# Earlier requests for the last ternary weight chunks, and later places for the last four units, in an eight-core attention and ternary-FFN kernel

## The chip, the cores and the metric

The kernel runs on all 8 cores of one Trainium2 chip. Each core works alone on its own 1024 rows of the output; no core waits for another. The metric is the device time in microseconds of the slowest core. Engines are named as in the profile: PE is TensorE, DVE is VectorE, ACT is ScalarE, POOL is GpSimd, SP is SyncE.

## The reference

One layer on x of 8192 x 2048. The attention part is a layer norm, a projection to q, k and v, an RMS norm of q and k over all 2048 columns, a rotation of q and k by position (rope), causal attention with 16 heads of 128 and a window of 1024 positions, and a projection by Wo. The FFN part quantizes its input and its weight to three values and adds a random variation to the weight:

```python
x = x + attn(layernorm(x), Wqkv, q_norm_w, k_norm_w, Wo)
# ffn:  x_q = ternary(x, 0.33, 0.5);  w_q = ternary(weight, 0.2, 0.6)
#       out = einsum('bsd,od->bso', x_q, w_q + rram_variation)
x = x + ffn(layernorm(x), weight, rram_variation)
```

## The kernel before

**Stages.** A core takes 2048 tokens (its own 1024 and the 1024 before them). It norms and transposes them, projects V's first 512 columns (V0), then Q, then K, then V's other three blocks of 512 columns (V1, V2, V3), and then runs attention, Wo, the second norm and the FFN. The projections are 160 groups of 16 matmuls, numbered by `g`: V1 is groups 112 to 127, V2 is 128 to 143, V3 is 144 to 159. `pj_mm` counts the groups that PE has finished, `pj_free` the groups that ACT has copied out of PSUM (`v_evac`).

**Weights.** `BLOCKS` numbers the 512-column blocks of Wqkv: block 9 is V1, block 10 is V2, block 11 is V3. A block has one of two halves of the buffer RW (`wslot(b)`), and four quarters with a semaphore each (`w_in`); PE waits for quarter k just before the matmul d = 4k of the block's first group (`w_wait` in `v_group`). `w_load(b)` on GpSimd waits until the block two places earlier is used up (`pj_mm` at `BLOCKS[b - 2][2]`) and issues the four quarter loads. For block 10 each quarter has a wait of its own: `pj_mm` at 114, 117, 120 and 123.

**Ternary units.** The 2048 x 2048 ternary weight plus variation is prepared on DVE in 64 units of 128 x 512 (`ff_unit(u)`): two operations that make the three values from a weight chunk `fw(k)` and one that adds the variation chunk `fr(k)`. One pair of chunks serves two units (k = u // 2). Units 0 to 55 are done earlier. The last eight, 56 to 63, need chunks 28 to 31, which GpSimd loads (`ffl_load(k)`, two DMAs) into the two places in RC that hold K's cosine and sine in raw form until the tables are made; hence the wait `tab >= 12`. Chunks 30 and 31 take the places of 28 and 29 again, so chunk 30 is asked for once `ff_out` is 58. The results of four units lie in the second half of `stg` and go to HBM by `ffl_store(14)` and `ffl_store(15)`; unit 60 writes the place of unit 56 and waits, ahead of its third operation, until store 14 has landed (`ffl_spill[0]`). V3's first copy out of PSUM waits until all 64 units are done, and ACT's attention part waits for store 15.

**Order on DVE around the change.** After K's projection DVE makes the four K tables (`k_table`), then rotates K in 32 steps of four operations each (`rope(16 + k, ...)`, lines 890 to 895). `FF_LATE` says after which of the 32 rotations a late unit is done. Only after the 32nd rotation does DVE come to attention, where its first operation for score tile i is the row maximum (line 967, `s_max`).

**Order on PE around the change.** PE goes through V1, V2 and V3 without regard to the rotations. V3's last four groups (156 to 159) lie inside attention's start: after group 155 come the scores of tiles 0 and 1 (`s_last(0)`, `s_wide(0)`, `s_wide(1)`), then group 156, then, behind a wait for `s_max >= 1`, `s_last(2)`, `s_last(1)`, `s_wide(2)` and group 157, then `s_wide(3)` and group 158, then the scores of a further step and group 159, which waits for ACT's copy of group 158.

**GpSimd's queue** is one program in order: blocks 2 to 10 of weights, the wait for the tables, chunks 28 and 29, block 11, chunk 30, store 14, chunk 31, store 15, and then the scaling of the probabilities in attention. SP's queue in this stretch holds the stores of V1 and V2 to HBM; it isn't touched.

Of the kernel before, what the change touches and what calls it, by code (L numbers as in the profile page):

```python
# [32 lines left out]
NFF = 64  # L33
NFF_B = 44
NFF_K = 56
FF_LATE = {3: 56, 4: 57, 5: 58, 6: 59, 8: 60, 9: 61, 10: 62, 11: 63}


FF_AT = {}
# [22 lines left out]
def build_nc():  # L62
# [80 lines left out]
    def wslot(b):  # L143
        return RW[:, 8192 * (b % 2):8192 * (b % 2 + 1)]
# [7 lines left out]
    def vstg(n):  # L152
        return stg[:, 512 * (n % 4):512 * (n % 4 + 1)]
# [19 lines left out]
    def fw(k):  # L173
        if k < NFF_B // 2:
            return RB32[:, 12288 + 1024 * (k % 2):12288 + 1024 * (k % 2 + 1)]
        return RC32[:, 4096 + 1024 * (k % 2):4096 + 1024 * (k % 2 + 1)]

    def fr(k):
        if k < NFF_B // 2:
            return RB32[:, 14336 + 1024 * (k % 2):14336 + 1024 * (k % 2 + 1)]  # L180
        return RC32[:, 6144 + 1024 * (k % 2):6144 + 1024 * (k % 2 + 1)]
# [22 lines left out]
    def prob(n):  # L204
        if n % 4 == 2:
            return sqb[:, 0:1152]
        if n % 4 == 3:
            return stg[:, 2560:3712]
        return RW[:, 5888 + 1152 * (n % 4):5888 + 1152 * (n % 4 + 1)]
# [80 lines left out]
    with nc.Block() as block:  # L290
# [104 lines left out]

        @block.gpsimd
        def _(e):
            def w_load(b):
                c, g0, g1 = BLOCKS[b]
                if b >= 2:  # L400
                    e.wait_ge(pj_mm, BLOCKS[b - 2][2] + (6 if b == 9 else 0))
                for k in range(4):
                    if (6 <= b <= 8 and k) or b == 10:
                        e.wait_ge(pj_mm, BLOCKS[b - 2][2] + 3 * k + (2 if b == 10 else 0))
                    e.dma_start(out=wslot(b)[:, 2048 * k:2048 * (k + 1)],  # L405
                                in_=wqkv_d[c][:, 2048 * k:2048 * (k + 1)]).then_inc(w_in[b % 2][k], 16)

            w_load(0)
            for t in range(NT):
                if t == 10:  # L410
                    e.wait_ge(ln_out, 13)
                    w_load(1)
                e.wait_ge(pj_free, t + 1)
                e.dma_start(out=vhbm[0][:, 512 * t:512 * (t + 1)], in_=vstg(t)).then_inc(v0_spill[t % 4], 16)
            def ffl_load(k):
                c, i = divmod(k, 8)
                e.dma_start(out=fw(k), in_=wfT_d[c][:, 1024 * i:1024 * (i + 1)]).then_inc(fwl_in[k % 2], 16)
                e.dma_start(out=fr(k), in_=rrT_d[c][:, 1024 * i:1024 * (i + 1)]).then_inc(frl_in[k % 2], 16)

            def ffl_store(q):  # L420
                e.wait_ge(ff_out, 4 * q + 4)
                e.dma_start(out=ffhbm[q // 4][:, 2048 * (q % 4):2048 * (q % 4 + 1)],
                            in_=stg[:, 2048:4096]).then_inc(ffl_spill[q % 2], 16)

            for b in range(2, 11):
                w_load(b)

            e.wait_ge(tab, 12)
            ffl_load(28)
            ffl_load(29)  # L430
            w_load(11)
            e.wait_ge(ff_out, 58)
            ffl_load(30)
            ffl_store(14)
            ffl_load(31)
            ffl_store(15)
            def wo_load(c, k):
                e.dma_start(out=RB[:, WOB[c] + 2048 * k:WOB[c] + 2048 * (k + 1)],
                            in_=wo_d[c][:, 2048 * k:2048 * (k + 1)]).then_inc(wo_in[c], 16)


            for n in range(NSTEP):
                e.wait_ge(p_rcp, n + 1)
                e.tensor_scalar(out=prob(n), in0=prob(n), scalar1=rinv[:, n % 4:n % 4 + 1], scalar2=1.0, op0=ALU.mult,  # L444
                                op1=ALU.mult).then_inc(p_out, 1)
                if n >= 36 and n % 32 in (4, 8, 12, 16):
                    c = n // 32 - 1
                    e.wait_ge(s_mm, 32 * (c + 1))
                    wo_load(c, n % 32 // 4 - 1)
                if n in (106, 114, 122):  # L450
                    k = (n - 106) // 8
                    e.wait_ge(s_mm, 8 * (13 + k))
                    wo_load(3, k)
            e.wait_ge(s_mm, NSTEP)
            wo_load(3, 3)
# [364 lines left out]
        def _(e):  # L820
# [24 lines left out]
            def ff_unit(u):  # L845

                k, c = u // 2, slice(512 * (u % 2), 512 * (u % 2 + 1))
                late = u >= NFF_K
                t = sq.bitcast(BF16) if late else tmp
                if late:  # L850
                    e.wait_ge(fwl_in[k % 2], 16 * ((u - NFF_K) // 4 + 1))
                else:
                    e.wait_ge(fw_in[k % 2], 16 * (k // 2 + 1))
                if u >= 1:
                    e.wait_ge(ff_out, u)
                e.tensor_single_scalar(t[:, 0:512], fw(k)[:, c], 0.2, ALU.is_gt).then_inc(ff_gt, 1)
                e.wait_ge(ff_gt, u + 1)
                e.scalar_tensor_tensor(t[:, 512:1024], fw(k)[:, c], -0.2, t[:, 0:512], ALU.is_lt, ALU.subtract).then_inc(ff_lt, 1)
                if late:
                    e.wait_ge(frl_in[k % 2], 16 * ((u - NFF_K) // 4 + 1))  # L860
                else:
                    e.wait_ge(fr_in[k % 2], 16 * (k // 2 + 1))
                e.wait_ge(ff_lt, u + 1)
                if u == 0:
                    for i in range(4):
                        e.wait_ge(v0_spill[i], 16 * 4)
                if u == NFF_K:
                    e.wait_ge(ff_spill[1], 16 * 7)
                elif u == NFF_K + 4:
                    e.wait_ge(ffl_spill[0], 16)  # L870
                elif u % 4 == 0 and u >= 8:
                    e.wait_ge(ff_spill[u // 4 % 2], 16 * (u // 8))
                e.scalar_tensor_tensor(fo(u), fr(k)[:, c], 1.0 / 0.6, t[:, 512:1024], ALU.mult, ALU.subtract).then_inc(ff_out, 1)
# [14 lines left out]
            def rope(k, z, cosr, sinr, done):  # L888

                e.tensor_mul(tmp[64:128, :], z[0:64, :], sinr[0:64, :]).then_inc(rope_t, 1)  # L890
                e.tensor_mul(tmp[0:64, :], z[64:128, :], sinr[64:128, :]).then_inc(rope_t, 1)  # L891
                e.wait_ge(rope_t, 2 * k + 2)
                e.tensor_mul(z, z, cosr).then_inc(rope_m, 1)  # L893
                e.wait_ge(rope_m, k + 1)
                e.tensor_add(z, z, tmp[:]).then_inc(done, 1)
# [53 lines left out]
            for k in range(32):  # L949
# [7 lines left out]
                rope(16 + k, z, k_cos[:, c], k_sin[:, c], k_rope)  # L957
                if k in FF_LATE:
                    ff_unit(FF_LATE[k])

# [119 lines left out]
```

## Time and profile before

| what | us |
|---|---|
| time before, median of 3 runs (lowest, highest) | 1082.98 (1082.08, 1083.3) |
| span of the profiled execution, slowest core (core 4) | 1080.4 |
| spans of all eight cores | 1071.0 to 1080.4 |
| PE busy | 1013.9 (94%) |
| DVE busy | 731.9 (68%) |
| ACT busy | 438.0 (41%) |
| POOL busy | 204.2 (19%) |

The median lies 2.6 us above the span of the profiled execution. Times inside the trace count from the first instruction of the core in question. The busy shares are means over very different stages: in the projections PE is busy all the time and DVE has other work beside it, in attention PE and DVE are both nearly full. So a change in one stage is read from the waits of that stage.

### The profile page before, as it was taken

What the parts mean: (1) busy time and instruction counts of PE and PEld (TensorE: products, weight loads), DVE (VectorE), ACT (ScalarE), POOL (GpSimd) and SP (SyncE); (2) the same over time, 40 slices, a digit from 0 to 9 for tenths busy, and PEclk for the clock granted to TensorE, in tenths of its full rate; (3) what the DMA queues carried; (4) which work ended last, traced back from release to release, by engine and by line L of the source; (5) the groups of instructions that cost most, each with busy time, mean ns of one, the idle gap of its engine ahead of it and who ended that gap; (6) DMA issues with size and microseconds to landing.
All of it is one profiled execution on the core that took longest, in us unless ns stands there. A gap on an engine that the chain in (4) does not pass through costs nothing.

```text
span 1080.4 us, 19138 instructions; the slowest of 8 cores (1071.0 to 1080.4 us)
## 1 busy us (share of the span) xinstructions
PE 1013.9 (94%) x6284; PEld 536.5 (50%) x6284; DVE 731.9 (68%) x1222; ACT 438.0 (41%) x737; POOL 204.2 (19%) x222
## 2 busy tenths in 40 slices
PE   0899999999999999999999788888888999999998
PEld 0455444444444444444444376666667644444443
DVE  2783344488888764877688599999999576661221
ACT  1785333333333332311111499999999500000000
POOL 0012000000000000011000166766667400000000
PEclk9999999999999999999999899999999999999999
DMA  8986779854867859558400122554226282227222
GB/s 168 292 262 144 161 170 214 175 140 133 186 187 175 203 157 221 148 115 161 165 31 1 40 79 80 136 179 118 42 78 120 40 254 39 40 39 234 98 79 78
DMA packets 57380, 145.34 MB, mean 135 GB/s; under 512 B 21698, under 2 KB 25794, under 8 KB 53314
## 3 DMA queue, kind: packets, MB, share of 16 engines
q1 hardware_dynamic: 45858, 103.19, 30.9%
q0 software_dynamic: 11424, 40.90, 21.6%
q8 instruction: 55, 0.90, 0.3%
q14 instruction: 43, 0.35, 0.1%
HBM read 147.21 MB, written 26.21 MB: 161 GB/s over the span
## 4 chain that ended last, share of the span: by engine, by line
PE 67%; DVE 13%; DMA 7%; issue 6%; ACT 5%; DVEq 0%; POOL 0%; ACTq 0%; SPq 0%; POOLq 0%
PE ps L490 28%; PE ps L600 10%; PE ps L700 10%; PE ps L481 9%; DVE RW L967 5%; DMA RC<-rrT 3%; PE ps L561 3%; ACT sq L802 3%; PE ps L656 3%; PE ps L618 3%; DMA RW<-wqkv 2%; DVE RB L893 2%; DVE tmp L891 2%; DVE tmp L890 2%; DMA ffhbm<-stg 1%
## 5 line engine op out<-in xcount | busy, mean ns | idle before, releaser
L490 PE MATMUL ps<-RA,RW 128*128 128x512 bf16 x1536 | 332.2, 379 | 0.5 <-ACT sq L770 0.5
L490 PEld LDWEIGHTS ps<-RA,RW 128*128 128x128 bf16 x1536 | 150.2, 98 | 181.9 <-issue 1.0
L481 PE MATMUL ps<-RW,RA 128*128 128x512 bf16 x1024 | 228.8, 384 | 0.2 <-ACT RC L723 0.2
L967 DVE TENSOR_SCALAR_CACHE_REDUCE RW<-ps 128x1152 f32<-128x1152 f32 x128 | 173.0, 1352 | 15.5 <-PE ps L561 10.3
L481 PEld LDWEIGHTS ps<-RW,RA 128*128 128x128 bf16 x1024 | 100.6, 99 | 120.4 <-issue 6.2
L561 PE MATMUL ps<-RB,RC 128*128 128x512 bf16 (+1 forms) x384 | 90.8, 326 | 32.5 <-DVE RW L967 32.5
L911 DVE TENSOR_TENSOR ps<-ps,sq 128x512 f32<-128x512 f32 x90 | 62.6, 697 | 79.7 <-ACT sq L770 79.7
L600 PE MATMUL ps<-RB,RC 128*128 128x512 bf16 x512 | 111.2, 379 | 0.0
L767 ACT ACTIVATE RB<-ps,qkw_s 128x512 bf16<-128x512 f32 x64 | 44.0, 688 | 138.9 <-PE ps L490 136.0
L444 POOL TENSOR_SCALAR RW<-RW,rinv 128x1152 bf16<-128x1152 bf16 x64 | 78.1, 1229 | 107.2 <-DVE rinv L981 106.6
L405 POOL DMA_DIRECT2D RW<-wqkv x48 | 25.7, 546 | 371.8 <-PE ps L490 281.6
L802 ACT ACTIVATE RW<-RW,negm 128x1152 bf16<-128x1152 f32 x64 | 80.6, 1260 | 0.1
L600 PEld LDWEIGHTS ps<-RB,RC 128*128 128x128 bf16 x512 | 50.0, 98 | 59.6 <-issue 0.2
L1017 DVE SCALAR_TENSOR_TENSOR sq<-ps,RA 128x512 f32<-128x512 f32 x32 | 21.9, 691 | 82.8 <-PE ps L700 55.0
L723 ACT CAST stg<-ps 128x512 bf16<-128x512 f32 x48 | 28.1, 586 | 100.7 <-PE ps L481 100.7
L770 ACT ACTIVATE sq<-ps 128x512 f32<-128x512 f32 x96 | 56.6, 589 | 9.9 <-DVE ps L911 9.9
L561 PEld LDWEIGHTS ps<-RB,RC 128*128 128x128 bf16 x384 | 30.7, 97 | 59.3 <-issue 42.7
L564 PE MATMUL ps<-RW,ident 128*128 128x128 bf16 x256 | 56.2, 220 | 0.0
L700 PE MATMUL ps<-RB,RC 128*128 128x512 bf16 x256 | 55.4, 379 | 0.0
L700 PE MATMUL ps<-RW,RC 128*128 128x512 bf16 x256 | 55.4, 379 | 0.0
L827 DVE BATCH_NORM_STATS2 bnst<-RB 128x6 f32<-128x512 f32 x64 | 39.6, 681 | 23.0 <-DMA RB<-x_all 23.0
L767 ACT ACTIVATE RC<-ps,qkw_s 128x512 bf16<-128x512 f32 x32 | 22.0, 687 | 73.4 <-PE ps L490 73.4
(115 smaller groups left out, 1245.5 us busy)
## 6 DMA issues: line engine op xcount, KB each, us to landing
RW<-wqkv POOLq DMA_DIRECT2D x48, 512.0 KB, 11.3
RB<-x_all SPq DMA_DIRECT2D x16, 1024.0 KB, 7.5
RB<-wfT SPq DMA_DIRECT2D x22, 512.0 KB, 7.2
RB<-rrT SPq DMA_DIRECT2D x22, 512.0 KB, 9.2
RB<-wo POOLq DMA_DIRECT2D x16, 512.0 KB, 5.3
RA<-x_all SPq DMA_DIRECT2D x8, 1024.0 KB, 11.1
y<-sq SPq DMA_DIRECT2D x32, 256.0 KB, 3.0
ffhbm<-stg SPq DMA_DIRECT2D x14, 512.0 KB, 10.6
```

The costliest lines, as they stand in the source:

```text
L444: e.tensor_scalar(out=prob(n), in0=prob(n), scalar1=rinv[:, n % 4:n % 4 + 1], scalar2=1.0, op0=ALU.mult, op1=ALU.mult).then_inc(p_out, 1)
L481: m = e.matmul(vbank(g), xlnT(d, 128 * t, 128), wslot(b)[:, 512 * d:512 * (d + 1)], start=(d == 0), stop=(d == 15))
L490: m = e.matmul(bank(g % 3), wslot(b)[:, 512 * d + 128 * hh:512 * d + 128 * (hh + 1)], xlnT(d, tok, 512), start=(d == 0), stop=(d == 15))
L561: m = e.matmul(ps[:, base + 128 * cut:base + 128 * k1], q_ap(n), kT(HEADS[p], 128 * (j + cut), 128 * (k1 - cut)), start=cut == k0, stop=no ...
L564: m = e.matmul(ps[:, base + 128 * u:base + 128 * (u + 1)], ident[:], mask, start=False, stop=i == len(masked) - 1)
L600: m = e.matmul(bank(n % 4), qT(p, 128 * j, 128), RB[:, WOB[c] + 512 * h:WOB[c] + 512 * (h + 1)], start=(p == 0), stop=(p == NH - 1))
L700: m = e.matmul(bank((n + 4) % 8), qT(d, 128 * j, 128), ffw(c, d), start=(d == 0), stop=(d == 15))
L767: e.activation(out=dst, in_=bank(g % 3), func=AF.Identity, scale=wcol)
L770: e.activation(out=sqs(k), in_=bank(g % 3), func=AF.Square).then_inc(pj_free, 1)
L802: e.activation(out=prob(i), in_=sm(i), func=AF.Exp, scale=-1.0, bias=negm[:, i % 4:i % 4 + 1], accum_out=rowsum[:, i % 4:i % 4 + 1]).then_ ...
L911: e.tensor_add(acc, acc, sqs(k)).then_inc(rms_acc, 1)
L967: e.tensor_scalar(out=sm(i), in0=scores(i), scalar1=-1.0, scalar2=None, op0=ALU.mult, op1=ALU.min, accum_out=negm[:, i % 4:i % 4 + 1]).the ...
```

## The change

In GpSimd's program `w_load` can issue some quarters of a block. Block 10's last quarter moves behind the wait for the tables and the requests for chunks 28 and 29. Block 11 moves from between chunk 29 and chunk 30 to between chunk 31 and store 15; since store 14, which waits for unit 59, stands ahead of it, block 11 is now asked for after unit 59. Units 60 to 63 go from after rotations 8, 9, 10, 11 to after rotations 10, 11, 12, 13. No operation and no byte is added or taken away.

```diff
-FF_LATE = {3: 56, 4: 57, 5: 58, 6: 59, 8: 60, 9: 61, 10: 62, 11: 63}
+FF_LATE = {3: 56, 4: 57, 5: 58, 6: 59, 10: 60, 11: 61, 12: 62, 13: 63}
...
-            def w_load(b):
+            def w_load(b, quarters=range(4)):
...
-                for k in range(4):
+                for k in quarters:
                     if (6 <= b <= 8 and k) or b == 10:
                         e.wait_ge(pj_mm, BLOCKS[b - 2][2] + 3 * k + (2 if b == 10 else 0))
...
-            for b in range(2, 11):
+            for b in range(2, 10):
                 w_load(b)
 
+            w_load(10, range(3))
             e.wait_ge(tab, 12)
             ffl_load(28)
             ffl_load(29)
-            w_load(11)
+            w_load(10, range(3, 4))
             e.wait_ge(ff_out, 58)
             ffl_load(30)
             ffl_store(14)
             ffl_load(31)
+            w_load(11)
             ffl_store(15)
```

## Rows read from the trace of the kernel before

**Rows 1.** Spans of the cores, with the granted TensorE clock.

```profile
core 1: 1079.9 us, clock 0.997
...
core 3: 1078.4 us, clock 0.998
core 4: 1080.4 us, clock 0.997
```

**Rows 2.** PE's waits from 590 us on: us in total, times, longest.

```profile
PE ps L561 <- DVE RW L967: 32.5, 63, 5.1
```

**Rows 3.** PE in order: start, us, what, count, idle before.

```profile
448.53 141.75 PE L481 MATMUL ps<-RW,RA 128*128 128x512 bf16 x656
...
591.26 3.62 PE L481 MATMUL ps<-RW,RA 128*128 128x512 bf16 x16
600.03 0.80 PE L561 MATMUL ps<-RB,RC 128*128 128x128 bf16 x3 [5.15 <-DVE RW L967]
...
601.26 5.72 PE L481 MATMUL ps<-RW,RA 128*128 128x512 bf16 x16
606.82 0.38 PE L561 MATMUL ps<-RB,RC 128*128 128x512 bf16 x1
...
607.36 3.62 PE L481 MATMUL ps<-RW,RA 128*128 128x512 bf16 x16
...
611.80 3.61 PE L481 MATMUL ps<-RW,RA 128*128 128x512 bf16 x16 [0.17 <-ACT RC L723]
```

**Rows 4.** Busy times of a stretch; PEclk stands third from the end.

```profile
600.00:607.00 7.00, 6.97 (x23) 2.92 (x24) 2.90 (x5) 4.31 (x6) 2.22 (x2) 0.61 0.43 144
```

**Rows 5.** DVE in order, the row maximum behind the last rotation.

```profile
598.52 1.35 DVE L967 TENSOR_SCALAR_CACHE_REDUCE RW<-ps 128x1152 f32<-128x1152 f32 x1
```

**Rows 6.** DVE's waits for DMAs, 466 to 600 us.

```profile
DVE sq L856 <- DMA RC<-wfT: 14.1, 2, 7.2
DVE stg L873 <- DMA ffhbm<-stg: 1.9, 1, 1.9
```

**Rows 7.** DVE in order: first rotation, units 56 and 60.

```profile
468.01 0.69 DVE L890 TENSOR_TENSOR tmp<-RB,RC 64x1024 bf16<-64x1024 bf16 x1 [0.17 <-DVE RC L886]
...
487.21 0.43 DVE L856 TENSOR_SCALAR sq<-RC 128x512 bf16<-128x512 f32 x1 [6.90 <-DMA RC<-wfT]
...
517.64 0.43 DVE L856 TENSOR_SCALAR sq<-RC 128x512 bf16<-128x512 f32 x1 [7.17 <-DMA RC<-wfT]
```

**Rows 8.** GpSimd's DMA issues in order, with its waits.

```profile
466.51 0.53 POOL L405 DMA_DIRECT2D RW<-wqkv  x1 [9.83 <-PE ps L481]
476.87 0.53 POOL L405 DMA_DIRECT2D RW<-wqkv  x1 [9.83 <-PE ps L481]
477.39 0.54 POOL L417 DMA_DIRECT2D RC<-wfT  x1
...
494.13 2.13 POOL L405 DMA_DIRECT2D RW<-wqkv  x4 [14.63 <-PE ps L481]
...
504.90 0.54 POOL L422 DMA_DIRECT2D ffhbm<-stg  x1 [7.57 <-DVE stg L873]
```

**Rows 9.** Issue to landing: chunk 28's weight, block 11's four quarters, store 14.

```profile
DMA to landing us min/median/max: 9.7/9.7/9.7
...
DMA to landing us min/median/max: 7.4/12.5/19.3
...
DMA to landing us min/median/max: 15.8/15.8/15.8
```

**Rows 10.** PE on cores 1 and 3: groups 156 and 159.

```profile
591.84 3.62 PE L481 MATMUL ps<-RW,RA 128*128 128x512 bf16 x16
...
611.84 3.61 PE L481 MATMUL ps<-RW,RA 128*128 128x512 bf16 x16 [0.17 <-ACT RC L723]
...
591.25 3.62 PE L481 MATMUL ps<-RW,RA 128*128 128x512 bf16 x16
...
609.73 3.61 PE L481 MATMUL ps<-RW,RA 128*128 128x512 bf16 x16 [0.17 <-ACT RC L723]
```

## The prediction

> **What bounds the kernel now.** I read the spans of the cores first [rows 1]: core 4 ends last with 1080.4 us, core 1 is 0.5 us behind it and core 3 another 1.5. The median of the runs is 1083.0, 2.6 above the span of the profiled execution; I work in the trace and add 2.6 at the end. Second come PE's waits from attention's start on [rows 2]. There are 63 of them for DVE's row maximum, 32.5 us in all, and one alone has 5.1 us. Third, PE in order [rows 3] shows where this one lies and what stands ahead of it. From 448.5 to 590.3 us PE has no pause: 656 matmuls in 141.75 us, 0.216 us each, so a group of 16 takes 3.46. Group 156 starts at 591.26 and is through at 594.72. The next matmul comes at 600.03, after 5.3 us without work. What it waits for is the first row maximum, which DVE starts at 598.52 with no idle time ahead of it [rows 5], because it comes straight from the last rotation. So around 595 us the path is DVE's: the rotations of K and the late ternary units end too late, and PE's own work ahead of attention is done before them.
>
> Last I ask why DVE is late. Its waits for DMAs in the stretch of the rotations [rows 6] are 14.1 us for two weight chunks and 1.9 us for a store, 16.0 in all. DVE in order [rows 7] gives the places: unit 56 sat idle 6.9 us until chunk 28 had landed, unit 60 sat idle 7.2 us for chunk 30, and its third operation then waited for store 14.
>
> **What PE's wait costs.** More than its length, since PE also runs slower behind it. The four score matmuls and their masks between 600.03 and 601.26 take 1.23 us; the same pattern ahead of group 159 takes 611.80 - 0.17 - (607.36 + 3.46) = 0.81. Group 157 takes 606.82 - 601.26 = 5.56 us against 3.46 [rows 3]. The granted clock of 600 to 607 us is 0.61 of full [rows 4], so most of it ran at 1.2 GHz instead of 2.4, after 5.3 us in which the engine did nothing. That makes 5.31 + 0.42 + 2.10 = 7.8 us on core 4 that go if the wait goes. As a check, the whole stretch from group 156 to group 159 without wait and at full clock is 3.46 + 0.81 + 3.46 + 0.54 + 3.46 + 0.98 = 12.7 us (0.54 from 606.82 to 607.36; 0.98 with the 0.17 for ACT); it took 20.5.
>
> **How much of DVE's idle time must go.** From the start of the row maximum to PE's restart 1.5 us pass (598.52 to 600.03). To have PE find it at 594.72, DVE must be through with the rotations by 593.2, that is 5.3 us earlier. The scores of tile 0 are there at about 591.0, so nothing earlier than that can help. Of the 16.0 us of idle time 5.3 must go, and the other 10.7 are spare.
>
> **Part 1: chunks 28 and 29 ahead of block 10's last quarter.** The tables are done when the first rotation starts, at 468.0 [rows 7]. Quarter 2 of block 10 is issued at 466.5, so GpSimd stands at the tables' wait just in time and asks for chunk 28 at 467.9 instead of 477.4 [rows 8], 9.5 us earlier. It took 9.7 us to land [rows 9], with a quarter of block 10 issued half a microsecond ahead; in the new order quarter 2 stands 1.4 us ahead. With the same duration it lands at 477.6, and unit 56 is reached at 487.21 - 6.90 = 480.3. The 6.9 us of idle time go. Were the landing as slow as the slowest of block 11's quarters (19.3 us [rows 9]), it would be there at 487.2 and nothing gone; were it no slower than the 7.4 of the fastest, at 475.3. I take 9.7, the same transfers in nearly the same company.
>
> Block 10's last quarter now stands behind the tables' wait and four DMA issues on GpSimd's queue, some 470 us, but its own wait holds it until 476.9 as before [rows 8]. PE needs it at the thirteenth matmul of V2: V2 starts at 494.1, where the issue of block 11 was released, plus 12 x 0.216, so 496.7. That leaves 19.8 us, more than the slowest 19.3. Cost nothing; past 19.8 us, one for one.
>
> **Part 2: block 11 behind store 14 and chunk 31.** Before, four quarters of block 11 went out at 494.1 to 496.3, and chunk 30, store 14 and chunk 31 stood behind them [rows 8]. Now chunk 30 is asked for as soon as unit 57 is done. That unit ended about 494.4 (unit 56 starts at 487.21, then two units and one rotation, 7.2 us), so now about 487.5. Unit 60 wants it after two more rotations than before. Four rotations take 480.31 - 468.01 = 12.3 us, so two take 6.2; from unit 56 to unit 60 DVE worked 510.5 - 487.2 = 23.3 us (510.5 is 517.64 less its 7.17 idle). Unit 60 starts at 480.3 + 23.3 + 6.2 = 509.8, 22 us after the request: its 7.2 us of idle time go, even with a landing of 19.3.
>
> Store 14 is asked for at 504.9 - 6.9 = 498.0, when unit 59 is through, with block 11 behind it instead of ahead. With the 15.8 us of before [rows 9] it lands at 513.8 and unit 60's third operation (at about 511) waits 2.8; with anything under 13 us the wait is nil. I take nil, with 2.8 as the bound; both lie inside the spare time.
>
> Block 11 is asked for behind unit 59, at some 500 us, 6 later than before. V3 starts at 494.1 + 16 x 3.46 = 549.5. With a landing of 19.3 it has 30 us of cover. Behind it on GpSimd is only store 15, which waits for unit 63.
>
> **Part 3: units 60 to 63 two rotations later.** The work is the same, only its order changes. Unit 63 ends near 526, and V3's first copy, which waits for all units, comes at 549.5 + 3.5. Nothing waits.
>
> **Sum.** The rotations end at 598.5 - 16.0 = 582.5 (585.3 by the bound of the store), well under 593.2. DVE then waits for the scores, and PE is the bound from 448 us to group 159 without a break. What is late next is ACT's copy of group 158, 0.17 us now. From the first row maximum to group 159 ACT had 611.8 - 598.5 = 13.3 us; now it has 604.0 - 591.0 = 13.0, so up to 0.3 could come back. Core 4 wins 7.8: 1072.6. The other cores must be read too, since the slowest sets the time [rows 10]: core 1 needs 20.0 us from group 156 to 159, wins 7.3 and ends at 1072.6; core 3 needs 18.5, wins 5.8 and ends at 1072.6. So 1072.6 + 2.6 = **1075.2 us**. Attention behind it starts earlier as a whole; its loads are released by its own steps and move with it.
>
> **Rivals.** (a) *The waits shrink only in part.* DMA engines carry chunks 28 and 29 beside V's stores and other cores' loads; if chunk 28 lands over 17 us after its request and store 14 keeps its wait, less than 5.3 us is left for PE. If 3 of the 5.3 go, PE still idles 2.3 and keeps some of the low clock: 1078 to 1080. For it: the landings spread from 7.4 to 19.3. Against it: the removal of either chunk's wait alone (6.9 or 7.2) is already enough.
>
> (b) *No change*, 1082 to 1084: the request is in fact not earlier, or the idle time moves to a later unit in full. Against it: rows 7 and 8 give 9.5 us between the tables' end and the issue.
>
> (c) *Slower: the requests starve beside a busy DVE.* Now both chunks are asked for while DVE runs operation on operation. Suppose GpSimd's DMAs got going only when DVE pauses. Chunk 28 then starts at 480.3, where DVE itself runs dry, and lands 9.7 later at 490.0, 2.8 later than before; chunk 30 starts when DVE gets to unit 60, at 490.0 + 23.3 + 6.2 = 519.5, and lands at 529.2, which is 11.6 later, less the 6.2 of rotations already done: 5.4 us. PE's wait grows by as much: 1086 to 1088. It decides from the point where DVE's idle time is above the present 16.0. Against it: block 11's quarters went out at 494.1, inside a stretch from 487.2 to 510.5 in which DVE had no such pause, and the first landed in 7.4 us [rows 7 to 9]. The Trainium skill, page "SBUF — State Buffer", section "SBUF: two separate sides", has this rule: a DMA issued from GpSimd can't have its descriptors written while VectorE holds the shared port in a two-port mode. By that rule this change asks at the wrong moment; by the 7.4 us the holds here are too short to matter.
>
> **How the numbers follow.** Forecast as worked out 87%, (a) 6%, (b) 4%, (c) 3%. The forecast's own range comes from which core ends last: a win of 5.8 on 1083.0 gives 1077.2, 7.8 on the lowest run (1082.1) gives 1074.3; with 0.3 for ACT and half a microsecond of spread on both sides, 1073.7 to 1078.0. It holds more than 8 in 10, so I leave it there. A measurement can tell about 0.2%, 2.2 us, from no change; faster 0.93, same 0.04, slower 0.03.
>
> **What would show it.** In the changed profile: chunk 28's DMA issued near 468 with unit 56 not idle; no idle time at unit 60, now after rotation 10; the last rotation ending near 582 and then DVE idle, released by PE's scores; no PE wait ahead of group 157 and a granted clock of 1.0 there; block 11's issue near 500; no PE wait at V2's or V3's first group; group 159 near 604 on core 4. Wrong if PE still waits for the row maximum there, if a wait of PE for ACT or a weight quarter has come up, or if PE's waits inside attention grow by what was won.

## The result, and the profile after

The changed kernel takes 1075.6 us (median), the kernel before 1082.8; the ratio is 0.9929 with a 95% interval of 0.9916 to 0.9942, so 7.7 us less (6.3 to 9.1). Forecast were 1075.2 us and 7.8 us less. Runs in which one die had a much lower clock are left out of every ratio here, and medians that hold such runs are read with the ratio beside them.

The spans of the changed kernel, core 4 and the two slowest (before: [rows 1]):

```profile
core 4: 1070.6 us, clock 0.999
core 5: 1073.2 us, clock 1.000
core 6: 1073.3 us, clock 0.998
```

PE's waits on core 6, the slowest, from 560 us on, as us in total, times, longest (before: [rows 2]):

```profile
PE ps L563 <- DVE RW L969: 27.3, 62, 0.8
```

The total falls from 32.5 to 27.3 us, that is by the one long wait of 5.1; the other 62 stay. PE in order on the same core, with start, us, what, count, idle before (before: [rows 3]):

```profile
449.85 141.75 PE L483 MATMUL ps<-RW,RA 128*128 128x512 bf16 x656
...
592.58 3.62 PE L483 MATMUL ps<-RW,RA 128*128 128x512 bf16 x16
596.03 0.49 PE L563 MATMUL ps<-RB,RC 128*128 128x128 bf16 x3
...
596.68 3.62 PE L483 MATMUL ps<-RW,RA 128*128 128x512 bf16 x16
...
600.68 3.62 PE L483 MATMUL ps<-RW,RA 128*128 128x512 bf16 x16
...
605.12 3.61 PE L483 MATMUL ps<-RW,RA 128*128 128x512 bf16 x16 [0.17 <-ACT RC L725]
```

The stretch 600 to 607 us on core 6, the granted clock third from the end (before: [rows 4]):

```profile
600.00:607.00 7.00, 6.83 (x37) 3.17 (x36) 2.39 (x3) 3.35 (x5) 2.13 (x2) 1.00 0.00 1
```

From 449.9 us PE runs without a pause through V1 to V3, over group 156 (592.58) and into group 157 (596.68). That one now takes 3.46 us from start to the next matmul; in the kernel before it took 5.56 [rows 3]. The clock is 1.00 where it was 0.61. From the start of group 156 to that of group 159 it is 605.12 - 592.58 = 12.54 us on this core, and 12.43 to 12.55 us on the other seven. Before it was 20.5 on core 4, 20.0 on core 1 and 18.5 on core 3 [rows 3, 10]. Core 6 comes to V1 1.3 us later than core 4 of the kernel before did (449.85 against 448.53), so 1.3 us is to be added to the prediction's times, which are those of core 4, before they are compared with core 6.

DVE in order on core 6, with units 56 and 60 and the first row maximum (before: [rows 5, 7]):

```profile
469.33 0.69 DVE L892 TENSOR_TENSOR tmp<-RB,RC 64x1024 bf16<-64x1024 bf16 x1 [0.17 <-DVE RC L888]
...
481.54 0.42 DVE L858 TENSOR_SCALAR sq<-RC 128x512 bf16<-128x512 f32 x1
...
510.73 0.42 DVE L858 TENSOR_SCALAR sq<-RC 128x512 bf16<-128x512 f32 x1
...
592.34 1.36 DVE L969 TENSOR_SCALAR_CACHE_REDUCE RW<-ps 128x1152 f32<-128x1152 f32 x1 [8.58 <-PE ps L566]
```

GpSimd's requests on core 6 (before: [rows 8]):

```profile
469.72 0.53 POOL L417 DMA_DIRECT2D RC<-wfT  x1 [1.37 <-DVE RC L888]
...
478.18 0.53 POOL L405 DMA_DIRECT2D RW<-wqkv  x1 [6.36 <-PE ps L483]
489.13 0.53 POOL L417 DMA_DIRECT2D RC<-wfT  x1 [10.43 <-DVE stg L875]
...
499.04 0.54 POOL L422 DMA_DIRECT2D ffhbm<-stg  x1 [8.86 <-DVE stg L875]
...
500.61 2.14 POOL L405 DMA_DIRECT2D RW<-wqkv  x4
```

Neither unit has idle time ahead of it. The idle time has moved to the row maximum, where DVE now waits 8.58 us for PE's scores: the rotations end at 592.34 - 8.58 = 583.8, and PE is the bound. GpSimd asks for chunk 28 at 469.72, 0.4 us after the first rotation starts, for chunk 30 at 489.13 and for block 11 at 500.61. Issue to landing on core 6 (before: [rows 9]), first of chunk 28's weight:

```profile
DMA to landing us min/median/max: 6.9/6.9/6.9
```

Of store 14:

```profile
DMA to landing us min/median/max: 5.2/5.2/5.2
```

Of block 11's four quarters:

```profile
DMA to landing us min/median/max: 13.9/17.6/21.1
```

### The profile page after: what moved, and what is told of

Its sections match the earlier page's. It is cut to its first block, busy times and chain, and to the rows that moved or that the text cites. A ratio compares the mean times of both kernels' runs of the same rounds, so it can differ in the third digit from the quotient of the medians.

```text
span 1073.3 us, 19139 instructions; the slowest of 8 cores (1068.5 to 1073.3 us)
## 1 busy us (share of the span) xinstructions
PE 1010.6 (94%) x6284; PEld 536.1 (50%) x6284; DVE 731.9 (68%) x1222; ACT 438.3 (41%) x737; POOL 204.2 (19%) x222
## 4 chain that ended last, share of the span: by engine, by line
PE 82%; ACT 5%; DVE 5%; issue 4%; DMA 3%; DVEq 0%; ACTq 0%; POOL 0%; SPq 0%; POOLq 0%
PE ps L492 31%; PE ps L483 20%; PE ps L602 10%; PE ps L702 10%; DVE RW L969 4%; PE ps L563 3%; ACT sq L804 3%; PE ps L658 3%; PE ps L620 3%; DMA RW<-wqkv 2%; PE ps L518 1%; DMA RB<-x_all 1%; ACT RW L798 1%; PE ps L566 1%; ACT stg L798 0%
## 5 line engine op out<-in xcount | busy, mean ns | idle before, releaser
L969 DVE TENSOR_SCALAR_CACHE_REDUCE RW<-ps 128x1152 f32<-128x1152 f32 x128 | 172.9, 1352 | 23.7 <-PE ps L563 10.7
L563 PE MATMUL ps<-RB,RC 128*128 128x512 bf16 (+1 forms) x384 | 90.3, 325 | 27.4 <-DVE RW L969 27.3
```

The source lines that it names most:

```text
L563: m = e.matmul(ps[:, base + 128 * cut:base + 128 * k1], q_ap(n), kT(HEADS[p], 128 * (j + cut), 128 * (k1 - cut)), start=cut == k0, stop=no ...
L969: e.tensor_scalar(out=sm(i), in0=scores(i), scalar1=-1.0, scalar2=None, op0=ALU.mult, op1=ALU.min, accum_out=negm[:, i % 4:i % 4 + 1]).the ...
```

## The experiments

All are compared with the kernel before on the same chip and in the same rounds, and the ratio is what to read: the kernel before had a median of 1082.3 us beside the first four runs, 1084.3 beside the reciprocals and the added matmuls, and 1081.9 beside the last two, while most forecasts in us go by 1083. The theory is that PE pays only for the time by which DVE ends the rotations too late, plus a stretch at the low clock behind the pause. The rivals give the gain to a single one of the three parts, to each removed wait on its own, or to something other than DVE's end. Diffs are against the changed kernel, but for part 3 alone and the matmuls in PE's wait, which are against the kernel before.

### Part 1 alone: chunks 28 and 29 earlier

```diff
-FF_LATE = {3: 56, 4: 57, 5: 58, 6: 59, 10: 60, 11: 61, 12: 62, 13: 63}
+FF_LATE = {3: 56, 4: 57, 5: 58, 6: 59, 8: 60, 9: 61, 10: 62, 11: 63}
...
             w_load(10, range(3, 4))
+            w_load(11)
             e.wait_ge(ff_out, 58)
...
             ffl_load(31)
-            w_load(11)
```

> Edit: only chunks 28 and 29 ahead of block 10's last quarter; block 11 and units 60 to 63 stay where they were. Theory (DVE has to end the rotations 1.5 us ahead of PE's end of group 156; what counts is the sum of DVE's idle time at all its late units): unit 56 waits for nothing, so unit 60 is reached 6.9 us earlier, at about 503.6 on a core like core 4, but chunk 30 is still asked for behind block 11, at 496.2, and lands at about 517.5. The idle time moves from unit 56 to unit 60, about 14 us there, and the rotations end where they did: 1082 to 1083.5 us, ratio 1.000. Rival (each wait that is removed pays for itself): 6.9 us less idle time is more than the 5.3 that PE waits, so the full gain, 1075.5 us.

Measured: 1084.7 us, ratio to the kernel before 1.0025 (1.0002 to 1.0048), no gain. DVE on its slowest core, at units 56 and 60:

```profile
480.82 0.42 DVE L858 TENSOR_SCALAR sq<-RC 128x512 bf16<-128x512 f32 x1
...
517.66 0.43 DVE L858 TENSOR_SCALAR sq<-RC 128x512 bf16<-128x512 f32 x1 [13.76 <-DMA RC<-wfT]
```

PE on the same core, its pause and group 157:

```profile
600.15 0.80 PE L563 MATMUL ps<-RB,RC 128*128 128x128 bf16 x3 [4.68 <-DVE RW L969]
...
601.38 5.50 PE L483 MATMUL ps<-RW,RA 128*128 128x512 bf16 x16
```

Issue to landing of the weights of chunks 30 and 31:

```profile
DMA to landing us min/median/max: 20.7/22.0/23.2
```

Unit 56 starts at once, and unit 60 pays for it with 13.76 us where it had 7.17 [rows 7]: its chunk still stands behind block 11 and lands over 20 us after its request. PE waits 4.68 us and then has the low clock. Taking away one wait of a chain whose next wait ends at a fixed time brings nothing. That the run is even 0.25% slower, at the edge of its interval and over 1 us above the 1082 to 1083.5 that I had expected, isn't explained.

### Part 2 alone: block 11 behind chunk 31

```diff
-FF_LATE = {3: 56, 4: 57, 5: 58, 6: 59, 10: 60, 11: 61, 12: 62, 13: 63}
+FF_LATE = {3: 56, 4: 57, 5: 58, 6: 59, 8: 60, 9: 61, 10: 62, 11: 63}
...
-            w_load(10, range(3))
+            w_load(10)
...
             ffl_load(29)
-            w_load(10, range(3, 4))
```

> Edit: only block 11 behind chunk 31; chunks 28 and 29 are asked for at 477.4 as in the kernel before, units 60 to 63 stay after rotations 8 to 11. Theory: unit 56 still waits some 7 us, chunk 30 is asked for at about 495 and is there when unit 60 is reached, store 14 is asked for at about 505 with only chunk 30 ahead of it and lands within some 5 us, as in the changed kernel, so 9.1 us of idle time go. The rotations end at about 589.4, earlier than the 593.2 that PE needs: the full gain, 1075 to 1076.5 us. Rival (the gain needs the earlier request of chunk 28): half or less of it, 1078 to 1080 us.

Measured: 1074.6 us, ratio 0.9922 (0.9899 to 0.9944), the full gain. DVE on the slowest core:

```profile
488.10 0.43 DVE L857 TENSOR_SCALAR sq<-RC 128x512 bf16<-128x512 f32 x1 [7.10 <-DMA RC<-wfT]
...
490.88 0.69 DVE L874 SCALAR_TENSOR_TENSOR stg<-RC,sq 128x512 bf16<-128x512 f32 x1 [1.55 <-DMA RC<-rrT]
...
512.49 0.42 DVE L857 TENSOR_SCALAR sq<-RC 128x512 bf16<-128x512 f32 x1
...
591.71 1.36 DVE L968 TENSOR_SCALAR_CACHE_REDUCE RW<-ps 128x1152 f32<-128x1152 f32 x1
```

Unit 56 keeps its wait of 7.1 us, and its third operation waits another 1.55 for the variation chunk, which the expectation doesn't have. Unit 60 has no wait, and the first row maximum comes at 591.7 instead of 598.5, early enough. This move alone gives all that the change gives.

### Part 3 alone: the last four units two rotations later

```diff
-FF_LATE = {3: 56, 4: 57, 5: 58, 6: 59, 8: 60, 9: 61, 10: 62, 11: 63}
+FF_LATE = {3: 56, 4: 57, 5: 58, 6: 59, 10: 60, 11: 61, 12: 62, 13: 63}
```

> Edit: only units 60 to 63 two rotations later, GpSimd's order as before. Theory: unit 56 waits 6.9 us as before; unit 60 is reached 6.2 us later and so waits that much less, about 1 us for chunk 30 and up to 2 for store 14. 6.2 us of idle time go, the rotations end at about 592.3 on a core like core 4, 0.9 us ahead of the point where PE would notice: nearly the full gain, 1075.5 to 1077 us, with the smallest margin of the four. Rival (a late unit only moves the work and the loads decide): no gain, 1082 to 1083 us.

Measured: 1074.4 us, ratio 0.9928 (0.9908 to 0.9948), also the full gain, with GpSimd's order untouched. DVE on the slowest core:

```profile
487.88 0.43 DVE L856 TENSOR_SCALAR sq<-RC 128x512 bf16<-128x512 f32 x1 [7.02 <-DMA RC<-wfT]
...
518.29 0.43 DVE L856 TENSOR_SCALAR sq<-RC 128x512 bf16<-128x512 f32 x1 [0.85 <-DMA RC<-wfT]
...
521.40 0.69 DVE L873 SCALAR_TENSOR_TENSOR stg<-RC,sq 128x512 bf16<-128x512 f32 x1 [1.89 <-DMA ffhbm<-stg]
...
592.97 1.35 DVE L967 TENSOR_SCALAR_CACHE_REDUCE RW<-ps 128x1152 f32<-128x1152 f32 x1
```

Idle times are 7.0, 0.85 and 1.89 us, and the row maximum is 5.6 us earlier than before; PE doesn't pause. The forecast for it (0.9 us for the chunk, up to 2 for the store, a row maximum at about 592.3) was met within a microsecond, and so was the point that PE needs it by.

### Parts 1 and 2, the units at their old places

```diff
-FF_LATE = {3: 56, 4: 57, 5: 58, 6: 59, 10: 60, 11: 61, 12: 62, 13: 63}
+FF_LATE = {3: 56, 4: 57, 5: 58, 6: 59, 8: 60, 9: 61, 10: 62, 11: 63}
```

> Edit: the whole new order of GpSimd, units 60 to 63 at their old places after rotations 8 to 11. Theory: unit 56 waits for nothing; unit 60 is reached at about 503.6 with chunk 30 there (asked for at 487.5, about 5 us to land); store 14 is asked for at 498 and takes about 5 us, so unit 60's third operation at 504.8 finds it done or waits a microsecond. The rotations end as early as in the changed kernel, the time is the same: 1075 to 1076.5 us. Rival (two rotations of room are needed for store 14): a wait of several us at unit 60; below 9 us it would still cost nothing, above it PE would wait again, 1077 us or more.

Measured: 1075.0 us, ratio 0.9927 (0.9903 to 0.9952). Unit 60, its third operation and the row maximum:

```profile
504.46 0.42 DVE L858 TENSOR_SCALAR sq<-RC 128x512 bf16<-128x512 f32 x1
...
505.85 0.69 DVE L875 SCALAR_TENSOR_TENSOR stg<-RC,sq 128x512 bf16<-128x512 f32 x1 [0.17 <-DVE sq L860]
...
592.25 1.36 DVE L969 TENSOR_SCALAR_CACHE_REDUCE RW<-ps 128x1152 f32<-128x1152 f32 x1 [8.54 <-PE ps L566]
```

Store 14 is no wait at unit 60 even without the two rotations, and DVE idles 8.54 us ahead of the row maximum, as in the changed kernel. With the new order on GpSimd the move of the units adds nothing that can be measured.

### More work on DVE: 2, 4 and 5 reciprocals

```diff
                 if k in FF_LATE:
                     ff_unit(FF_LATE[k])
+                if 20 <= k < 20 + N:                      # N = 2, 4, 5
+                    if k > 20:
+                        e.wait_ge(pad_done, k - 20)
+                    e.reciprocal(sq[:, 512:1024], sq[:, 0:512]).then_inc(pad_done, 1)
```

`pad_done` is a semaphore of its own, made at the top of the kernel.

> Edit: the changed kernel with two reciprocals of 128x512 on scratch memory added on DVE among the late rotations (behind rotations 20 and 21); a reciprocal of this shape took 3.35 us in the trace of the kernel before, with its wait about 3.45, so 6.9 us more work on DVE. Theory: in the changed kernel DVE idles 8.6 us ahead of the first row maximum, and PE wants the result another 2.2 us later; 6.9 us fit in. PE doesn't wait: ratio to the changed kernel 1.000, 1075 to 1076.5 us. Rival (the time follows DVE's end one for one): 1082 us.

> Edit: the same with four reciprocals, 13.8 us more work on DVE. Theory: 10.8 us fit in, PE is idle for about 3.0 us ahead of group 157; in the kernel before, core 7, which waited 2.9 us, had no low clock behind it and core 3 with 4.2 had 1.4 us of it, so the price is 3 us and up to 1.5 more: 1078 to 1080 us. Rival (any pause of PE brings the low clock, as on core 4): 5.5 us, 1081 us.

> Edit: the same with five reciprocals, 17.3 us more work on DVE, a little over the 16.0 us of idle time that the kernel before had. Theory: PE is idle for about 6.4 us and then has about 2.5 us of matmuls at the low clock: 8.9 us over the changed kernel, 1083.5 to 1085 us. So the loss of the kernel before is made again with its loads in good order. Rival (the kernel before lost its time elsewhere, in the loads and not in DVE's end): less than 8 us.

Measured: 1074.6, 1077.1 and 1082.0 us; ratios to the kernel before 0.991 (0.9891 to 0.9929), 0.9938 (0.9916 to 0.9959) and 0.9986 (0.9974 to 0.9998). The first row maximum with two reciprocals:

```profile
592.51 1.36 DVE L974 TENSOR_SCALAR_CACHE_REDUCE RW<-ps 128x1152 f32<-128x1152 f32 x1 [2.55 <-PE ps L567]
```

Group 156, PE's restart and group 157 with four, and then DVE's first row maximum:

```profile
591.86 3.62 PE L484 MATMUL ps<-RW,RA 128*128 128x512 bf16 x16
...
597.24 0.49 PE L564 MATMUL ps<-RB,RC 128*128 128x128 bf16 x3 [1.76 <-DVE RW L974]
...
597.89 3.62 PE L484 MATMUL ps<-RW,RA 128*128 128x512 bf16 x16
```

```profile
595.73 1.35 DVE L974 TENSOR_SCALAR_CACHE_REDUCE RW<-ps 128x1152 f32<-128x1152 f32 x1
```

PE's restart and group 157 with five:

```profile
599.38 0.80 PE L564 MATMUL ps<-RB,RC 128*128 128x128 bf16 x3 [4.59 <-DVE RW L974]
...
600.61 5.66 PE L484 MATMUL ps<-RW,RA 128*128 128x512 bf16 x16
```

The stretch 600 to 607 us with five, the granted clock third from the end:

```profile
600.00:607.00 7.00, 7.00 (x26) 2.94 (x25) 2.78 (x5) 4.30 (x8) 2.42 (x2) 0.66 0.39 138
```

With two, DVE idles 2.55 us instead of 8.58, so a reciprocal makes DVE's chain 3.0 us longer, with four 3.2; I had expected 3.45, and its own row has 3.35. Where the rest goes isn't shown. With four, the rotations end at 595.73, 3.87 us behind the start of group 156; in the changed kernel they ended 592.58 - 583.76 = 8.82 ahead of it. So four reciprocals come to 12.7 us, and PE has no work from 591.86 + 3.46 = 595.32 to 597.24, which is 1.9 us (the row puts 1.76 of them down to DVE). That makes 10.8 us that fit in; the prediction had 10.7 spare. Behind this pause group 157 runs at full clock. The time is 2.5 us over that with two, 0.6 more than the pause; each of the two ratios is known only to 0.2%. With five PE waits 4.59 us, group 157 takes 5.66 in the row, and the time is 7.4 us over that with two: 4.6 of wait, the rest, 2 to 3, in the stretch at the low clock. So DVE's end alone makes the loss of the kernel before again, with all loads in time. Both forecasts of the size, 1078 to 1080 and 1083.5 to 1085, were too high, by 0.9 and 1.5 us at their lower ends. The smaller price of a reciprocal is 1.1 us in the one and 1.8 in the other.

### The kernel before with 20 matmuls in PE's wait

```diff
                         if i % 2 == 0 and i + 1 < NSTEP:
+                            if i == 0:
+                                e.wait_ge(pj_free, END - 4)
+                                for d in range(20):
+                                    e.matmul(bank(6), xlnT(d % 16, 0, 128), wslot(11)[:, 512 * (d % 16):512 * (d % 16 + 1)],
+                                             start=True, stop=True)
                             e.wait_ge(s_max, i + 1)
```

> Edit: the kernel before, with 20 matmuls of 512 columns added on PE between group 156 and the wait for the first row maximum; they write a PSUM bank that group 157 overwrites, and they take 20 x 0.216 = 4.3 us. Theory (PE's wait costs its length and, on top, some 2.5 us at the low clock): the wait is as long as before, but PE is busy in most of it, and the matmuls behind it run at full clock; group 157 takes 3.5 us instead of 5.6. On core 4 it gains 2.5 us, on core 1 2.7, on core 3 1.4: 1080 to 1081.5 us. Rival (the long group 157 isn't the clock's doing but contention with DVE or DMA at that moment): no gain, 1082.8 us.

Measured: 1082.2 us beside 1084.3 for the kernel before; the ratio 0.9984 (0.9967 to 1.0001) is unclear by itself, though the 2.5 us that were forecast for core 4 lie inside it. The forecast of 1080 to 1081.5 us was missed by 0.7. PE on its slowest core, core 4:

```profile
595.00 4.48 PE L633 MATMUL ps<-RW,RA 128*128 128x512 bf16 x20
600.25 0.49 PE L561 MATMUL ps<-RB,RC 128*128 128x128 bf16 x3 [0.77 <-DVE RW L972]
...
600.90 3.40 PE L481 MATMUL ps<-RW,RA 128*128 128x512 bf16 x15
...
604.90 3.62 PE L481 MATMUL ps<-RW,RA 128*128 128x512 bf16 x16
...
609.34 3.61 PE L481 MATMUL ps<-RW,RA 128*128 128x512 bf16 x16 [0.17 <-ACT RC L728]
```

DVE's first row maximum on the same core (before: [rows 5]):

```profile
598.74 1.35 DVE L972 TENSOR_SCALAR_CACHE_REDUCE RW<-ps 128x1152 f32<-128x1152 f32 x1
```

The trace decides. On core 4 the row maximum comes as late as before and PE waits for it until 600.2, but behind the added matmuls (L633) group 157 takes 604.90 - 0.54 - 600.90 = 3.46 us, on this core and on the other seven; the stretch from group 156 (at 591.54, just ahead of the lines shown) to group 159 takes 17.8 us instead of 20.5 [rows 3]. Loads and DVE's work at that moment are those of the kernel before, so contention with them, the rival, isn't what made group 157 long. The 2.7 us are the low clock's share of the loss, forecast as 2.5; the remaining 5.3 over the 12.5 of the changed kernel are the wait.

### Block 11's quarters one by one

The changed kernel's trace had something that the prediction doesn't name: on four of eight cores ACT's copies of V2 wait for V's stores, up to 4.4 us at once and 9.2 in all on core 0, where the kernel before has no such wait. PE has no pause from it. This pair looks for the cause. In both kernels the eight transposing DMAs ahead of the FFN are plain copies, some 300 us behind the stretch in question, so the FFN part of the output isn't computed as the reference has it.

```diff
                 for k in quarters:
+                    if b == 11:
+                        e.wait_ge(pj_mm, V2 + 3 + 3 * k)
```

> Edit: the changed kernel, but the eight DMAs that transpose the quantized rows ahead of the FFN copy them as they are, so the FFN's result is left out of what its time means; this lies some 300 us behind the stretch in question. It is the base for the run beside it. Expected from both theories: the projections look as in the changed kernel, ACT waits up to 4.7 us for V's stores on some cores, PE from V2 to group 155 without a pause; the time within 3 us of the changed kernel.

> Edit: the same as the run beside it (plain copies ahead of the FFN, its result is left out), and block 11's four quarters asked for one at a time, three groups of PE apart (at groups 131, 134, 137 and 140, some 505 to 536 us) instead of four together at 500. Theory (store 14, chunk 31 and the four quarters in one burst fill the DMA engines and hold up the small stores of V on SP's queue): ACT's waits for those stores go to nil on all cores, the last quarter lands before 549, and the time is that of the run beside it within 0.2%, since the waits didn't reach PE. Rival (the stores are slow for another reason, such as the neighbour core's loads): ACT's waits stay. A gain of time would say that they did reach PE.

Measured: 1075.8 and 1075.4 us, ratios 0.9944 (0.9926 to 0.9962) and 0.9941 (0.9923 to 0.9958) to the kernel before. ACT's wait on core 3 with the burst, in total, times, longest:

```profile
ACT stg L725 <- DMA vhbm<-stg: 8.9, 3, 3.7
```

Landing of V's stores on core 3 between 490 and 535 us, first in the kernel before:

```profile
DMA to landing us min/median/max: 1.7/6.0/12.0
```

With the burst:

```profile
DMA to landing us min/median/max: 1.7/2.7/14.0
```

With the quarters one by one:

```profile
DMA to landing us min/median/max: 1.7/2.5/6.0
```

With the burst the slowest store takes 14.0 us, and ACT waits 8.9 us on this core (four of the eight cores wait). One by one it takes 6.0 (up to 7.4 on the others), ACT waits on no core, and the time is the same. So block 11's quarters, asked for together, hold up SP's small stores. That alone isn't new: in the kernel before, where they went out together with chunk 30, the slowest store already took 10.8 to 12.2 us on the eight cores, the median was higher than after the change, and ACT waited nowhere. New is how long the slowest takes, with store 14 and chunk 31 right ahead of the quarters. In the traces of all these kernels ACT waits on the cores whose slowest store takes 13.1 us or more, and on none where it takes 12.9 or less. That fits the ring of four buffers in `stg`: a store has to be done within four groups of PE, 4 x 3.46 = 13.8 us, less the time of ACT's copy. PE doesn't pause on any core of either run; I put that down to the PSUM banks that it has in hand, which no run tested.

## Why the prediction was right, step by step

- **The bound** is shown: with five reciprocals PE's pause and its price come back with all loads in time, and with two they don't.
- **The price of the pause** is right. 7.8 us were worked out for core 4, as 5.3 of idle time and 2.5 of low clock; the stretch has shrunk to 12.54 us (12.7 worked out), and the run with matmuls in the wait puts the second share at 2.7.
- **What must go**: 5.3 us, with 10.7 spare. Four reciprocals give 10.8 spare; part 3 alone, with little more than the 5.3, already has the whole gain.
- **The rotations' end**: 582.5 were worked out for core 4; 583.8 on core 6, less the 1.3 us by which this core is later, are the same.
- **Part 1**: chunk 28 landed 6.9 us after its request on core 6 and 5.5 to 8.5 on the others, where I had taken 9.7. The sense of the step holds, its size was 1 to 4 us off and hidden. What the sum leaves unsaid is that this part alone is worth nothing, as the run shows. Rival (a) claims, in so many words, that the removal of either chunk's wait alone is enough. That sentence is wrong for the first chunk: the second wait takes its place unless its own request is moved or its unit comes later. The prediction had looked at the waits as if they could be added up. For the second chunk the sentence is right, as part 2 alone shows. Rival (a)'s condition was wrong as well, by the prediction's own figures: with chunk 28 landing 17 us after its request, at 484.9, unit 56 waits 4.6 us and unit 60 not at all, and with up to 2.8 for store 14 at least 8.6 of the 16.0 us still go, more than the 5.3 needed.
- **Part 2**: chunk 30 and store 14 as worked out (chunk 30 asked for at 489.1, unit 60 at 510.7, both within 0.4 us of the prediction on core 6's time); the store took 5.2 us, and unit 60's third operation didn't wait, the value that I had taken. Block 11 was issued at 500.6 and landed within 21.1. What it does to SP's stores isn't in the prediction; it names only what stands on GpSimd's own queue.
- **Part 3**: nothing waits, as forecast. That it would be enough by itself follows from the prediction's own figures (6.2 against 5.3 us), but I didn't draw the conclusion.
- **ACT's share**: up to 0.3 us could have come back; the wait ahead of group 159 is still 0.17.
- **Rival (c)**, the requests that starve beside a busy DVE, with the Trainium skill's rule in "SBUF — State Buffer", section "SBUF: two separate sides": chunk 28 was asked for at 469.72 and landed 6.9 us later, at 476.6, while DVE went from rotation to rotation without idle time until unit 56 at 481.5. The trace shows no hold until DVE pauses, so the mechanism that (c) supposed for this kernel isn't there. It isn't a test of the page's rule: that speaks of VectorE in a two-port mode, and the prediction applied it without showing that the rotations (TENSOR_TENSOR) run in one.
- **The slowest core**: 1072.6 us were worked out for the span; it is 1073.3. It was core 6, not 1, 3 or 4. Which core ends last isn't fixed, but the range from 5.8 to 7.8 us covered it. The range's ends are a little off their own terms (1074.3 - 0.3 - 0.5 is 1073.5, and 1077.2 + 0.5 is 1077.7, against 1073.7 and 1078.0), which changes nothing.

## What to carry to other kernels

A wait of an engine that isn't the bound has a due time: find when the bound engine needs the result, and count only what comes later. Waits in a row on one engine don't add up, since removing the first may only lengthen the second; ask for each what its own request is queued behind. A burst of large loads is to be checked against the small stores of other queues too, where a reserve (here a ring of four buffers) can be used up before any time shows.

## What the runs showed of the hardware that was not expected

- The cost of the low clock doesn't follow the length of the pause. Behind waits of 1.7 to 1.9 us (four reciprocals, all cores) and of 2.9 us (core 7 of the kernel before) the 16 matmuls of group 157 ran at full clock, 3.62 us in their row, at 2.4 GHz. Behind 4.6 to 4.7 us (five reciprocals, all eight cores) the row has 4.5 to 5.7 us, part of it at 1.2 GHz. In the kernel before, 3.8 us (core 2) were followed by a group of 5.1 us from start to the next matmul and 4.2 us (core 3) by one of 4.4, so the longer pause had the shorter stretch at the low clock.
- Small stores of 128 KB on SP's queue took up to 14.0 us beside store 14, chunk 31 and block 11 issued within 4 us on GpSimd's queue, and at most 6.0 us with block 11 spread out, on the same core; in the kernel before, beside block 11 and chunk 30 issued within 3 us, up to 12.2.
